# Products without a reader in TensorE's gaps of a prologue, own banks for a gate, and a recurrence written out call by call

## What was changed

TensorE gets 24 products whose result nothing reads, and 8 more copies of one product that is read: before the first transpose, ahead of the first input products, ahead of the first `u @ W_x`, and twice around `head_dt`. The bank of the gate `res` differs now by half (banks 2 and 3 for h = 0, 4 and 5 for h = 1), and in the prologue TensorE and ScalarE take the halves in another order. The second part of the modulation product goes to bank 2 and comes after `u @ W_x`. The table that GpSimd makes is signalled in four parts. The loops over the states become lists of calls with the same order as before; waits that stood in front of a call moved into its function.

```diff
-        def res_banks(pair):
-            return psum[2:4] if pair == 0 else psum[0:2]
+        def res_banks(pair, half):
+            return psum[2 + 2 * half:4 + 2 * half] if pair == 0 else psum[0:2]
...
 # ScalarE, head_gate
-                if f == 0:
-                    act.wait_ge(res_done[1], 2)
...
 # ScalarE, prologue
+            cond_exp()
             head_x(0, 0)
             head_square(0, 0)
             head_x(0, 1)
             head_square(0, 1)
-            for h in range(2):
-                head_rstd(0, h)
+            head_rstd(0, 0)
+            head_rstd(0, 1)
             act.preload_act_table_set("silu_and_others")
-            act.wait_ge(s_w, ALL_W)
-            for h in range(2):
-                head_tap(0, h)
-            for h in range(2):
-                head_gate(0, h)
-            for h in range(2):
-                head_silu(0, h)
-                if h == 0:
-                    head_rank(0, 0)
+            head_tap(0, 0)
+            head_tap(0, 1)
+            head_silu(0, 0)
+            head_gate(0, 0)
+            head_silu(0, 1)
+            head_rank(0, 0)
+            head_gate(0, 1)
             head_rank(0, 1)
...
 # TensorE
+            def broadcast_c(pair, n):
+                g = pair * STATE + n
                 after(pe, cs_done, g)
-                pe.matmul(bC[:, :], sel[:, STATE + n, :], parts[pair][:, :], start=True,
-                          stop=True).then_inc(bcC_done, 1)
+                for _ in range(9 if g == 0 else 1):
+                    last = pe.matmul(bC[:, :], sel[:, STATE + n, :], parts[pair][:, :], start=True, stop=True)
+                last.then_inc(bcC_done, 1)
...
+            def keep_busy(bank, count):
+                for _ in range(count):
+                    pe.matmul(bank[:, 0:256], mean_w[:, :], mean_w[:, :].unsqueeze(1).broadcast_to([128, 2, 128]),
+                              start=True, stop=True)
...
+            pe.wait_ge(s_set_pool, 1)
+            keep_busy(psum[5], 8)
+            turn_cond()
             head_transpose(0, 0)
             head_center(0, 0)
             head_transpose(0, 1)
             head_var(0, 0)
             head_center(0, 1)
             mod_rows(range(0, 2), psum[3])
             head_var(0, 1)
-            for h in range(2):
-                head_u(0, h)
-            for h in range(2):
-                head_res(0, h)
-            pe.wait_ge(s_w, ALL_W)
-            mod_rows(range(2, 6), psum[4])
-            for h in range(2):
-                head_xdbl(0, h)
-            for h in range(2):
-                head_dt(0, h)
-            for pair in range(PAIRS):
-                mamba(pair)
+            keep_busy(psum[5], 4)
+            head_u(0, 0)
+            head_u(0, 1)
+            head_res(0, 0)
+            keep_busy(psum[5], 4)
+            head_xdbl(0, 0)
+            head_res(0, 1)
+            head_xdbl(0, 1)
+            mod_rows(range(2, 6), psum[2])
+            keep_busy(psum[3], 4)
+            head_dt(0, 0)
+            head_dt(0, 1)
+            keep_busy(psum[3], 4)
+            broadcast_b(0, 0)
+            broadcast_c(0, 0)
+            broadcast_b(0, 1)
+            broadcast_c(0, 1)
+            head_transpose(1, 1)
...
```

More of the change, by code:

```diff
@@ L464, in tail_gate, with make_table @@
                 pool.tensor_tensor(z[:, :, :], z[:, :, :], sr[e][:, :, :], ALU.mult).then_inc(z_done, 1)
-            def make_tables():
+            def make_table(layer, c):
                 half = DH // 2
                 pool.wait_ge(s_late, ALL_LATE)
[L470 to L480, removed]
+                scale_of = qks[:, layer, c, :]
+                pool.tensor_tensor(tables[:, layer, :, 2 * c, :], rope[:, :, 2 * c, :],
+                                   scale_of.unsqueeze(1).broadcast_to([128, 2, DH]), ALU.mult)
+                for s in range(2):
+                    o = 1 - s
+                    last = pool.tensor_tensor(tables[:, layer, :, 2 * c + 1, s * half:(s + 1) * half],
+                                              rope[:, :, 2 * c + 1, s * half:(s + 1) * half],
+                                              scale_of[:, o * half:(o + 1) * half].unsqueeze(1)
+                                              .broadcast_to([128, 2, half]), ALU.mult)
                 last.then_inc(s_made, 1)
@@ L486, in head_keep @@
                 pool.tensor_copy(tokens(x1, f), xs[:, :]).then_inc(x1_done, 1)
[L488 to L522, removed]
@@ L593, in _ @@
             head_keep(0)
-            for h in range(2):
-                for k in range(HALVES):
-                    head_delta(0, h, k)
-            for pair in range(PAIRS):
-                mamba(pair)
-            pool.wait_ge(hc_done, PAIRS * STATE)
+            head_delta(0, 0, 0)
+            head_delta(0, 0, 1)
+            head_delta(0, 1, 0)
+            head_delta(0, 1, 1)
+            weigh(0, 0)
+            make_table(0, 0)
+            make_table(0, 1)
+            make_table(1, 0)
+            make_table(1, 1)
+            weigh(0, 1)
+            weigh(0, 2)
+            weigh(0, 3)
+            weigh(0, 4)
+            weigh(0, 5)
+            head_keep(1)
+            weigh(0, 6)
+            weigh(0, 7)
+            weigh(0, 8)
+            weigh(0, 9)
+            head_split(1, 1)
+            weigh(0, 10)
+            head_delta(1, 1, 0)
+            weigh(0, 11)
+            head_delta(1, 1, 1)
+            weigh(0, 12)
+            weigh(0, 13)
+            head_du(1, 1)
+            weigh(0, 14)
+            weigh(0, 15)
+            weigh(1, 0)
+            weigh(1, 1)
+            weigh(1, 2)
+            tail_gate(0)
+            weigh(1, 3)
+            low_part(0, wqkv_whole, wqkv, 0)
+            weigh(1, 4)
+            weigh(1, 5)
+            low_part(1, w1_whole, w1, 0)
+            weigh(1, 6)
+            weigh(1, 7)
+            low_part(2, wqkv_whole, wqkv, 1)
+            weigh(1, 8)
+            weigh(1, 9)
+            low_part(3, w1_whole, w1, 1)
+            weigh(1, 10)
+            first_sets()
+            weigh(1, 11)
+            weigh(1, 12)
+            weigh(1, 13)
+            shift_rest(0)
+            weigh(1, 14)
+            weigh(1, 15)
             shift_rest(1)
@@ L631, in _, with cond_exp, decay @@
             act.preload_act_table_set("natural_log_exp_and_others")
[L633 to L637, removed]
+            def cond_exp():
+                act.wait_ge(s_mod, 1)
+                act.activation(condT[:, :], psum[2][:, 0:BATCH], ACT.Exp, scale=-1.0).then_inc(s_set_act, 1)
+            def decay(pair, n):
                 g = pair * STATE + n
                 r = n % 2
+                if n == 0:
+                    act.wait_ge(delta_done[1], pair * 2 + 2)
+                    after(act, delta_done[0], 2 if pair == 0 else 0)
+                if g == 0:
+                    act.wait_ge(s_set_dve, SET_DVE)
                 after(act, scan_done, g - 1)
@@ L771, in high_part @@
                     act.wait_ge(s_hi, 3 + 2 * layer)
+                else:
+                    act.wait_ge(s_wqkv, 16)
+                    after(act, s_late, ALL_LATE * layer)
                 act.activation(parts_of[0][:, layer, :], whole[layer][:, :], ACT.Copy).then_inc(s_hi, 1)
[L774 to L815, removed]
-                    if pair == LAST and n == 1:
-                        high_part(w1_whole, w1, 1)
-                    if pair == LAST and n == 14:
-                        squares(0, 0, 0)
-                        squares(0, 0, 1)
@@ L931, in _ @@
+            head_tap(0, 1)
[4 more added lines that the diff above has]
+            head_gate(0, 1)
             head_rank(0, 1)
             act.preload_act_table_set("natural_log_exp_and_others")
-            act.activation(a_neg[:, :, :], a_neg[:, :, :], ACT.Exp).then_inc(s_set_act, 1)
-            for h in range(2):
-                head_softplus(0, h, range(HALVES))
-            act.wait_ge(s_set_dve, SET_DVE)
-            for pair in range(PAIRS):
-                mamba(pair)
+            decay_rates()
@@ new lines, in _ @@
+            head_softplus(0, 0, range(HALVES))
+            head_softplus(0, 1, range(HALVES))
+            decay(0, 0)
+            keep_c(0, 0)
+            decay(0, 1)
+            keep_c(0, 1)
+            head_x(1, 1)
+            decay(0, 2)
+            keep_c(0, 2)
+            head_square(1, 1)
+            decay(0, 3)
+            keep_c(0, 3)
+            head_rstd(1, 1)
+            decay(0, 4)
+            keep_c(0, 4)
+            head_modulate(1, 1)
+            decay(0, 5)
+            keep_c(0, 5)
@@ new lines, in _ @@
+            head_tap(1, 1)
+            decay(0, 6)
+            keep_c(0, 6)
+            decay(0, 7)
+            keep_c(0, 7)
+            decay(0, 8)
+            keep_c(0, 8)
+            act.preload_act_table_set("silu_and_others")
+            head_gate(1, 1)
+            head_silu(1, 1)
+            act.preload_act_table_set("natural_log_exp_and_others")
+            decay(0, 9)
```

(310 more changed lines are left out.)

217 lines of the change are left out of this document (96 added, 121 removed).

## The computation

```python
h = _layernorm(x) * (1 + ca) + sa              # ca, sa: rows of silu(c) @ wmod
u, res = split(h @ W_in, 2)                    # 256 channels each
u = silu(conv(u) + conv_b)                     # 4 taps back in time
delta_r, Bm, Cm = split(u @ W_x, [64, 64 + 16])
delta = softplus(delta_r @ W_dt + b_dt)
deltaA = exp(delta * A)                        # per token, channel, state
deltaB_u = delta * Bm * u
h_t = deltaA_t * h_(t-1) + deltaB_u_t          # the recurrence
y_t = sum_n(h_t * C_t)
y = (y + u * D) * silu(res)
x = x + ga * (y @ W_out)
...                                            # layer norm, two attention + feed-forward layers
```

## Where the time went without the edit

| | |
|---|---|
| median of 3 runs | 374.35 us (373.0 to 375.21) |
| the profiled execution's own time | 376.34 us |
| its span (slowest core) | 374.5 us |
| spans of the 8 cores | 367.1 to 374.5 us |
| TensorE (PE) busy | 313.5 us, 84% |
| VectorE (DVE) busy | 299.8 us, 80% |
| ScalarE (ACT) busy | 258.2 us, 69% |
| GpSimd (POOL) busy | 197.0 us, 53% |
| mean granted TensorE clock, by core | 0.912 to 0.932 |

### One profiled run, no edit

The page is one execution under the profiler, slowest core; times in us unless marked ns, Lnnn a source line. Parts: engine busy times, 40 slices in busy tenths (PEclk is TensorE's granted clock), DMA queues, the critical chain, the costliest instruction groups (busy, mean ns, idle before and its releaser), DMA issues. The chain is left out here.

```text
span 374.5 us, 5934 instructions; the slowest of 8 cores (367.1 to 374.5 us)
## 1 busy us (share of the span) xinstructions
PE 313.5 (84%) x1889; PEld 207.9 (56%) x1889; DVE 299.8 (80%) x504; ACT 258.2 (69%) x513; POOL 197.0 (53%) x237
## 2 busy tenths in 40 slices
PE   3973787797966977577978999999999999998965
PEld 2741232233522323143547788888878888886844
DVE  3547989989799999979678989979798997875712
ACT  2557575789473555531667799897979989797733
POOL 3003685587768989656854654447455443640000
PEclk9965588989696989989989999999999999999986
DMA  6780000000000000000000000000000000000000
GB/s 132 197 227 6 1 2 0 1 0 0 0 0 2 0 1 1 0 0 0 2 0 2 1 4 2 0 3 3 2 0 3 2 1 2 18 2 15 2 14 14
DMA packets 10333, 6.14 MB, mean 16 GB/s; under 512 B 4817, under 2 KB 9407, under 8 KB 10303
## 3 DMA queue, kind: packets, MB, share of 16 engines
q1 hardware_dynamic: 9863, 5.57, 5.8%
q0 software_dynamic: 144, 0.07, 0.2%
q10 hardware_dynamic: 296, 0.13, 0.2%
HBM read 5.31 MB, written 0.52 MB: 16 GB/s over the span
## 5 line engine op out<-in xcount | busy, mean ns | idle before, releaser
L506 POOL TENSOR_TENSOR hst<-hst,cs 128x1024 f32<-128x1024 f32 x32 | 75.3, 2358 | 35.8 <-DVE hst L1097 33.1
L1097 DVE TENSOR_TENSOR_SCAN hst<-dA,dbu 128x1024 f32<-128x1024 f32 x32 | 73.1, 2286 | 3.1 <-ACT dA L643 2.1
L1529 PE MATMUL bank<-hst,ident 128*128 128x512 f32 x128 | 69.7, 676 | 3.2 <-DVE z L1117 3.0
L872 ACT ACTIVATE pr<-bank,nb,rn 128x128 f32<-128x128 f32 x128 | 48.3, 468 | 3.9 <-DVE nb L1231 2.7
L1577 PE MATMUL bank<-wqkv,hT 128*128 128x512 f32 x144 | 49.1, 452 | 1.2 <-DVE rot_b L1204 1.2
L643 ACT ACTIVATE dA<-delta,a_neg 128x510 f32<-128x510 f32 x64 | 42.3, 710 | 5.6 <-DVE hst L1097 4.2
L1529 PEld LDWEIGHTS bank<-hst,ident 128*128 128x128 f32 x128 | 27.4, 217 | 31.9 <-issue 25.1
L1091 DVE TENSOR_TENSOR dbu<-du,bank 128x1024 f32<-128x1024 f32 x32 | 39.3, 1227 | 6.9 <-PE bank L1504 4.2
L557 POOL TENSOR_TENSOR rot_a<-rot_a,rot_b 128x512 f32<-128x512 f32 x32 | 40.8, 1279 | 7.4 <-DVE rot_b L1204 6.4
L648 ACT ACTIVATE cs<-bank 128x512 f32<-128x512 f32 x32 | 18.9, 591 | 36.0 <-PE bank L1507 18.7
L1504 PE MATMUL bank<-parts,sel 96*128 96x512 bf16 x32 | 14.2, 444 | 29.5 <-DVE dbu L1091 29.5
(11 more groups left out here) (183 smaller groups left out, 673.6 us busy)
## 6 DMA issues: line engine op xcount, KB each, us to landing
wqkv_whole<-in_wqkv SPq DMA_DIRECT2D x2, 768.0 KB, 6.7
w_whole<-in_w SPq DMA_DIRECT2D x2, 341.0 KB
wo<-in_wo SPq DMA_DIRECT2D x1, 512.0 KB
out<-so SPq DMA_DIRECT2D x4, 128.0 KB, 1.8
xin<-in_x SPq DMA_DIRECT2D x2, 128.0 KB, 3.4
w_in<-in_W_in SPq DMA_DIRECT2D x1, 256.0 KB, 5.6
wmod<-in_wmod SPq DMA_DIRECT2D x1, 256.0 KB, 4.4
xin<-in_x SPq DMA_DIRECT2D x1, 256.0 KB, 8.5
```

What stands on the lines that cost most here:

```text
L506: pool.tensor_tensor(tile, tile, cs[n % 2][:, :].unsqueeze(1).broadcast_to([128, HALVES, TOK]), ALU.mult).then_inc(hc_done, 1)
L872: last = act.activation(pr[hp][:, k, :], sc[hp][:, k * 128:(k + 1) * 128], ACT.Exp, scale=rn[e % 2][t][:, h:h + 1], bias=nb[hp][:, k:k + 1])
L1097: dve.tensor_tensor_scan(hst[n % RING][:, :, :].rearrange("p k s -> p (k s)"), dA[n % 2][:, :, :, :].rearrange("p k b s -> p (k b s)"), db ...
L1529: last = pe.matmul(yp[k][:, :], ident[:, :], hst[n % RING][:, k, :], start=(n == 0), stop=(n == STATE - 1))
```

## Forecast, written ahead of the run

The prologue runs as a chain through all engines, then VectorE's products and scans bound the recurrence. About 1.2 us less in the prologue, less 0.5, plus up to 1 near 50 us: some 1.5 us, giving 372.8 us, range 369.5 to 376.0.

## On the chip

The edit saved 1.0% of the run time.

The changed kernel takes 371.29 us (median of 4 runs, 370.47 to 371.4) against 374.01 us of the kernel before in the same comparison: a ratio of 0.9900, 95% interval 0.9861 to 0.9938. That is 2.7 us, or a little over the 1.5 us that was forecast. The profiled execution took 371.21 us itself, its slowest core (core 5) spans 369.4 us, and the cores lie much closer together: 366.2 to 369.4 us, where they lay between 367.1 and 374.5 us. The mean granted TensorE clock is 0.939 to 0.944.

A forecast was written before the change was run, and what follows sets the result against it.

The forecast's parts named there:

- the SiLU near 18 us: Prologue: SiLU of the first half, no longer behind all gates (20.45 us), could start when its conv is done, near 18 us.
- 1.2 us for the whole prologue: Prologue: about 1.2 us less, before another 0.5 us is taken off in the sum.
- the fillers' price: Prologue: 0.5 us taken off the gain; the first eight fillers end at 5.1 to near 7 us, first real product at 5.25.
- The small modulation steps: Prologue, VectorE: thirteen steps, some 1.3 us, move from a gap onto its path; softplus part near 26.7 instead of 27.37 us.
- The 0.5 us that the second half's delta product was to gain: Prologue, TensorE: the delta product of the second half, at full clock, gives 0.5 us more.
- The wait near 50 us: Recurrence: up to 1 us gained from a wait for the second pair's norm near 50 us.
- The sum of 1.5 us: Whole kernel: about 1.2 us less in the prologue, less 0.5 us, plus up to 1 us near 50 us; some 1.5 us.
- the first eight delay the first real product: Prologue start: eight fillers from near 1.3 us end at 5.1 to near 7 us, against a first real product at 5.25 us.
- faster products give most of it back: Prologue, TensorE: faster products behind the first eight fillers give back most of the loss; no separate size given.
- the fillers ahead of the first spread row of B cost nothing: End of prologue: these fillers cost nothing, as VectorE still waits for delta.
- TensorE might stay slow throughout: Prologue: strongest opposite case; eight fillers of 0.94 us end at 8.8 us, 3.6 us late, later ones delay real products; about 378.5 us.

## Afterwards

### Why the prediction was right in its direction, and where its steps failed

The forecast was 372.8 us, 1.5 us less than before; measured were 371.29 us, 2.7 us less (ratio 0.9900, 0.9861 to 0.9938).

**The main cause.** The gain comes from the order of work; for the fillers as a whole no gain can be measured. With the banks and the order of the prologue alone the kernel took 372.94 us against 375.38 us, a ratio of 0.9932 (0.9906 to 0.9957); with all fillers taken out of the changed kernel it took 371.76 us against 375.31 us, 0.9919 (0.9885 to 0.9953). The fillers alone, put into the kernel before, gave 374.42 us against 375.31 us, 0.9984 (0.9959 to 1.0008): nothing that can be measured. The rest of the order's gain is a wait on GpSimd that moved, below.

**How the order gains.** Before, all four gates stood ahead of the SiLU of the first half, and the first of them waited until TensorE had written both halves into the shared banks; now the SiLU goes first, and the second half has its own banks. (New banks and new order were not taken apart, nor was the modulation product that moved behind the products with W_x.) The SiLU starts at 16.56 instead of 19.52 us (medians over the cores, no fillers), the first copy behind the product with W_x at 19.60 instead of 21.74 us, and VectorE's first recurrence product at 32.45 instead of 34.62 us. With the new order alone, and TensorE's input products as slow as before, the time from the first of them to that recurrence product fell from 22.69 to 20.52 us. This step of the prediction was right: it had the SiLU near 18 us, and named it as the source of the gain. Its size was too small: 1.2 us for the whole prologue, 0.7 us of it for the chain up to the softplus part, where the order gave 2.2 us; with the fillers' price taken off, 0.7 us was forecast, and in the changed kernel VectorE's first recurrence product came 1.53 us earlier (33.09 instead of 34.62 us).

**The small modulation steps.** The prediction charged VectorE's small steps (it counted thirteen, the timeline has ten), 1.3 us, and the fillers ahead of the delta product, and let the softplus part start near 26.7 instead of 27.37 us. It starts at 25.10 us in the slowest core. The steps did move onto VectorE's path, at 22.58 to 23.85 us, behind 2.49 us in which VectorE waited for the modulation product; but the projections came earlier than was counted, as the second product with W_x had ended by 21.75 us. The 0.5 us that the second half's delta product was to gain at full clock came on four cores, where it took 0.70 us; on the four others it took 1.22 us, as before.

**The wait near 50 us.** The prediction put up to 1 us on the end of VectorE's wait for the second pair's norm, and gave no cause for it. The wait, 0.97 us, did go, and its cause was one that the prediction had read past: the calls have the same order as before, but writing them out moved GpSimd's wait for the second scan from ahead of its tables to behind them. The tables need no scan. They start at 39.63 instead of 42.88 us, the product by C behind them at 43.52 instead of 46.77 us, ScalarE's third copy of C at 45.95 instead of 49.20 us, and the norm behind that copy is ready in time. With only this wait moved in the kernel before, the fifth scan came 4.04 instead of 5.11 us behind the fourth, at a granted clock of 0.50, and the kernel took 374.08 us against 375.38 us, 0.9962 (0.9940 to 0.9984). With the fillers alone the wait stayed, 0.96 us. This is the second cause of the gain. The sum of 1.5 us holds some 0.8 us for it, beside 0.7 us for the prologue, and it was 1.07 us; so most of what the prediction was short of lay in the prologue, where 1.53 us came.

**The fillers**, products that nothing reads. That the first eight delay the first real product, and that faster products give most of it back, was right, with the delay larger than taken: they end at 6.42 to 7.88 us by core, where 5.1 to near 7 was given, and the first real product starts at 7.28 instead of 4.57 us in the median. What the speed is worth shows in the time from TensorE's first input product to VectorE's first recurrence product. In the kernel before it is 22.69 us in the median; on core 3, where the input products took 1.96 instead of 3.75 us without any filler, it is 19.61 us. With the fillers alone in the kernel before it was 20.02 us, but the input products started 1.57 us later. In the new order there is less to win, as the SiLU no longer stands behind gates that wait for slow products: 19.52 us with the fillers and 20.51 us without, against a start 1.62 us later (13.57 and 11.95 us), so VectorE's first product comes 0.64 us later (33.09 and 32.45 us). The new order and the faster products shorten the same wait, and only the order does it without a delay ahead of it.

That the fillers ahead of the first spread row of B cost nothing was wrong on four of the eight cores: TensorE had been idle for 2.33 us before the last delta product, ran at half clock, and the four took 3.78 us; VectorE's first product waited 0.41 us for the row. On the four other cores it did not wait. With these four and the eight extra copies of the first row of C taken out, that wait was gone on all cores, and the time was the same within the interval (0.9895, 0.9851 to 0.9939). That TensorE might stay slow throughout, for 378.5 us, did not happen: from 7.5 us to some 27 us it ran at full speed.

The four input products took 3.75 us on most cores of the kernel before, and 1.89 us behind fillers. The Trainium skill, page "TensorE: Matmul & The Clock Gate", section "Part 1: The HAM clock gate", says that the array is at half its clock by default, and that activity sets it free. With that the traces agree.

**What stays open.** The prologue's gain and the norm's 1.07 us do not add up to the end of the recurrence in every kernel: with the tables moved alone, the last scan of the profiled execution started at 164.7 us against 164.6 us, though the timed runs were faster. Between 60 us and the last scan the granted clock differs by core and kernel (between 80 and 110 us 0.83 before and 0.93 after on core 6, but 0.94 and 0.89 on core 2), VectorE's waits for spread rows of B differ too (4.2 and 1.6 us on core 6, 1.5 and 3.6 us on core 2), and which part of the 2.7 us comes from that was not taken apart. Part of the 2.7 us is also that the cores lie closer together, since the time is that of the slowest: averaged over all cores and runs, those of the kernel before being timed beside the other experiments, a core's span fell from 370.3 to 367.9 us, 2.4 us.

Whether the changed kernel is better or worse for its fillers as a whole, the ratios cannot say: 0.9900 with and 0.9919 without lie inside each other's intervals. The mean spans show no difference either, 367.9 and 368.0 us, though the two kernels were not timed in the same comparison. They do show that, the other fillers being there, the first eight are worth having: without them the mean span was 369.0 us.

### What to carry to other kernels

Before an engine is kept warm, set what its speed is worth against what the fillers delay: here, in the old order, faster products were worth 2.7 us of the chain, and the fillers ahead of them took 1.6 us of it back; a SiLU taken out from behind the gates won 2.2 us without any filler, and left the fillers 1.0 us to win for 1.6 us of delay. Look for waits that stand ahead of work that does not need them; a wait inside the call that needs it, and not ahead of the group, can be worth 0.4% of a kernel. Fillers should end before the next real product is ready, and be counted at half clock where the engine was idle before them: here that was so on half of the cores. Compare the cores of one run too: a core that happened to be fast where the others were slow shows what the speed is worth, with no edit at all.

### What the runs showed of the hardware that was not expected

The granted clock of the windows reads 1.00 from the start, yet TensorE's first products ran at half speed: one product of 256 columns (two instructions) took 1.19 us in the kernel before and 0.67 us in the changed kernel, both in windows that read 1.00. On core 6 of the kernel before, this lasted to the input products, from 12.90 us on: they took 3.75 us, and the windows from 12 to 18 us read 1.00. Up to there the durations tell the speed, the clock column does not.

The clock fell at different times after the same idle time. In the changed kernel TensorE idled for 2.33 us before the last delta product on every core. On four cores that product took 1.22 us, where two alike before the gap had taken 0.59 us each, and the four fillers behind it took 3.78 instead of 1.89 us; the granted clock of core 5 was 1.00 from 26 to 27 us and 0.52 from 27 to 28 us, in the gap. On the four others the product took 0.70 us and the fillers 2.72 to 3.38 us; on core 1 the clock was 1.00 up to 29 us and 0.72 from 29 to 30 us, so it fell while TensorE was busy with the fillers. In the changed kernel without these four fillers and the eight copies, the product took 0.70 us on six cores and 1.22 us on two.

With the new order and no fillers, the clock stayed up longer: from 22 to 26 us the cores read 0.57 to 0.95, where in the kernel before six of them read 0.50 and the others 0.54 and 0.57. Which of the changed gaps between TensorE's products does this was not taken apart.
